# Order of the LSTM steps: runs begun ahead of the preceding run's end, length-1 chunks placed between steps of lengths 2 and 3, and a later tanh of lane 1

### What is the reference?

```python
def _lstm_last(Wih, Whh, bih, bhh, xs):          # xs [N, p, H], zero initial state
    def step(carry, x_t):
        h, c = carry
        g = x_t @ Wih.T + h @ Whh.T + bias
        i, f, gg, o = jnp.split(g, 4, axis=-1)
        c = jax.nn.sigmoid(f) * c + jax.nn.sigmoid(i) * jnp.tanh(gg)
        h = jax.nn.sigmoid(o) * jnp.tanh(c)
        return ((h, c), None)
...
for p in range(1, MAX_SKIP + 1):                 # MAX_SKIP = 4
    nw = Tv // p
    wins = h[:, :nw * p, :].reshape(Bv * nw, p, Hd)
    last = _lstm_last(Wih[p - 1], Whh[p - 1], bih[p - 1], bhh[p - 1], wins)
    idx = jnp.arange(nw) * p + (p - 1)
    h = h.at[:, idx, :].set(last.reshape(Bv, nw, Hd))
```

### What does the change do?

The list of steps becomes an explicit order: the first step of a run of length 2 to 4 comes one or two steps ahead of the preceding run's last one, and the last four length-1 chunks are placed between steps of lengths 2 and 3. For the two runs that are then open at once, the cell and the hidden parts get two buffers each; length-1 steps keep their cell in the I gate's buffer. Waits for a hidden state go by the run's own previous step. ScalarE leaves the tanh of lane 1 of a step with a hidden state, where a first step follows, until behind the I and G gates of lane 0 of that first step.

```diff
@@ -44,17 +44,33 @@
 
 def lane_steps():
 
-    steps = []
+    chunk = {}
     for p, chunks in ((1, 8), (2, 4), (3, 3), (4, 2)):
         windows, w0 = T // p, 0
         for c in range(chunks):
             nw = -(-(windows - w0) // (chunks - c))
-            steps += [(p, w0, nw, t) for t in range(p)]
+            chunk[p, c] = (p, w0, nw)
             w0 += nw
-    return steps
+    order = ((1, 0, 0), (1, 1, 0), (1, 2, 0), (1, 3, 0), (2, 0, 0), (1, 4, 0), (2, 0, 1), (2, 1, 0), (1, 5, 0),
+             (2, 1, 1), (2, 2, 0), (1, 6, 0), (2, 2, 1), (3, 0, 0), (1, 7, 0), (3, 0, 1), (2, 3, 0), (3, 0, 2),
+             (3, 1, 0), (2, 3, 1), (3, 1, 1), (3, 2, 0), (3, 1, 2), (3, 2, 1), (4, 0, 0), (3, 2, 2), (4, 0, 1),
+             (4, 0, 2), (4, 1, 0), (4, 0, 3), (4, 1, 1), (4, 1, 2), (4, 1, 3))
+    return [chunk[p, c] + (t,) for p, c, t in order]
 
 
 STEPS = lane_steps()
+
+
+def before(n):
+
+    p, w0, nw, t = STEPS[n]
+    return STEPS.index((p, w0, nw, t - 1))
+
+
+def turn_of(n):
+
+    p, w0, nw, _ = STEPS[n]
+    return [s[:2] for s in STEPS if s[0] > 1 and s[3] == 0].index((p, w0)) % 2
 
 
 def last_writer(n):
@@ -809,13 +825,13 @@
 
 
         with ExitStack() as ctx:
-            names = ("gi", "gf", "gg", "go", "cell")
+            names = ("gi", "gf", "gg", "go", "cell0", "cell1")
             buf = {n: sb(f"{n}_l", [P, LANES, 512], F32, ctx) for n in names if n not in ("gi", "gf")}
             for k, n in enumerate(("gi", "gf")):
                 buf[n] = l1_room[:, k * 1024:(k + 1) * 1024].rearrange("p (l n) -> p l n", l=LANES)
             buf["tc"], buf["h32"] = buf["gg"], buf["go"]
-            hhi = sb("hhi_l", [P, LANES, 512], F16, ctx)
-            hlo = sb("hlo_l", [P, LANES, 512], F16, ctx)
+            hhi = sb("hhi_l", [P, 2, LANES, 512], F16, ctx)
+            hlo = sb("hlo_l", [P, 2, LANES, 512], F16, ctx)
             NSTEP = len(STEPS)
             RSTEP = recurrent(NSTEP)
             gate_mm = [[count(f"gate_mm{L}_{g}", RSTEP if g == F else NSTEP) for g in range(4)] for L in range(LANES)]
@@ -827,21 +843,12 @@
             h_hi = [count(f"h_hi{L}", NSTEP) for L in range(LANES)]
             h_lo = [count(f"h_lo{L}", NSTEP) for L in range(LANES)]
 
-            def walk_steps(first, second):
-
-
-                for n in range(NSTEP):
-                    starts = STEPS[n][3] == 0
-                    for L in range(LANES):
-                        first(L, n)
-                        if not starts:
-                            second(L, n)
-                    if starts:
-                        for L in range(LANES):
-                            second(L, n)
-
             def width(n):
                 return STEPS[n][2] * LANE_B
+
+            def cell_of(n):
+
+                return "gi" if STEPS[n][0] == 1 else ("cell0", "cell1")[turn_of(n)]
 
             def state(H, L, n):
 
@@ -863,7 +870,7 @@
                         if t == 0 and last_writer(n):
                             pe.wait_ge(h_lo[L].sem, h_lo[L].done(0, last_writer(n)))
                         xs = [state(H, L, n) for H in ((Hhi, Hlo) if p == 1 else (H16hi, H16lo))]
-                        hs = [H[:, L, 0:N] for H in (hhi, hlo)]
+                        hs = [H[:, turn_of(n), L, 0:N] for H in (hhi, hlo)] if t else None
                         order = (I, G, F, O) if t else (I, G, O)
                         WX = WX1[:, :, :] if p == 1 else W16[:, 0, :, p - 2, :]
                         WH = None if t == 0 else W16[:, 1, :, p - 2, :]
@@ -879,11 +886,11 @@
                                 last.then_inc(gate_mm[L][g].sem, 1)
                         if t == 0:
                             return
-                        pe.wait_ge(h_hi[L].sem, h_hi[L].done(0, n))
+                        pe.wait_ge(h_hi[L].sem, h_hi[L].done(0, before(n) + 1))
                         for g in (I, G):
                             mm(WH, g, 0, hs[0])
                             mm(WH, g, 1, hs[0])
-                        pe.wait_ge(h_lo[L].sem, h_lo[L].done(0, n))
+                        pe.wait_ge(h_lo[L].sem, h_lo[L].done(0, before(n) + 1))
                         for g in (I, G):
                             mm(WH, g, 0, hs[1], stop=True).then_inc(gate_mm[L][g].sem, 1)
                         for g in (F, O):
@@ -903,14 +910,14 @@
                             gate_act[L][g].start(act)
                     dst = {I: "gi", F: "gf", G: "gg", O: "go"}
 
-                    def gates(L, n):
+                    def gates(L, n, which):
                         p, _, _, t = STEPS[n]
                         N = width(n)
                         if p > 1:
                             act.wait_ge(unscale_made, 1)
                         act.wait_ge(cell_made[L].sem, cell_made[L].done(0, n))
                         act.wait_ge(h_made[L].sem, h_made[L].done(0, n))
-                        for g in ((I, G, F, O) if t else (I, G, O)):
+                        for g in which:
                             seen = recurrent(n + 1) if g == F else n + 1
                             if g == O:
                                 act.wait_ge(h_lo[L].sem, h_lo[L].done(0, n))
@@ -924,10 +931,28 @@
                     def tanh_cell(L, n):
                         N = width(n)
                         act.wait_ge(cell_made[L].sem, cell_made[L].done(0, n + 1))
-                        nc.scalar.activation(buf["tc"][:, L, 0:N], buf["cell"][:, L, 0:N],
+                        nc.scalar.activation(buf["tc"][:, L, 0:N], buf[cell_of(n)][:, L, 0:N],
                                              ACT.Tanh).then_inc(tanh_made[L].sem, 1)
 
-                    walk_steps(gates, tanh_cell)
+                    late = None
+                    for n in range(NSTEP):
+                        if STEPS[n][3]:
+                            gates(0, n, (I, G, F, O))
+                            tanh_cell(0, n)
+                            gates(1, n, (I, G, F, O))
+                            if n + 1 < NSTEP and STEPS[n + 1][3] == 0:
+                                late = n
+                            else:
+                                tanh_cell(1, n)
+                        else:
+                            gates(0, n, (I, G))
+                            if late is not None:
+                                tanh_cell(1, late)
+                                late = None
+                            gates(0, n, (O,))
+                            gates(1, n, (I, G, O))
+                            tanh_cell(0, n)
+                            tanh_cell(1, n)
 
                 @block.vector
                 def _(dve):
@@ -952,13 +977,13 @@
                         dve.wait_ge(gate_act[L][G].sem, gate_act[L][G].done(0, n + 1))
                         if t == 0:
                             dve.wait_ge(tanh_made[L].sem, tanh_made[L].done(0, n))
-                            nc.vector.tensor_tensor(v["cell"], v["gi"], v["gg"], ALU.mult).then_inc(cell_made[L].sem, 1)
+                            nc.vector.tensor_tensor(v[cell_of(n)], v["gi"], v["gg"], ALU.mult).then_inc(cell_made[L].sem, 1)
                         else:
                             nc.vector.tensor_tensor(v["gi"], v["gi"], v["gg"], ALU.mult).then_inc(terms[L].sem, 1)
                             dve.wait_ge(gate_act[L][F].sem, gate_act[L][F].done(0, recurrent(n + 1)))
-                            nc.vector.tensor_tensor(v["gf"], v["gf"], v["cell"], ALU.mult).then_inc(terms[L].sem, 1)
+                            nc.vector.tensor_tensor(v["gf"], v["gf"], v[cell_of(n)], ALU.mult).then_inc(terms[L].sem, 1)
                             dve.wait_ge(terms[L].sem, terms[L].done(0, 2 * recurrent(n + 1)))
-                            nc.vector.tensor_tensor(v["cell"], v["gi"], v["gf"], ALU.add).then_inc(cell_made[L].sem, 1)
+                            nc.vector.tensor_tensor(v[cell_of(n)], v["gi"], v["gf"], ALU.add).then_inc(cell_made[L].sem, 1)
 
                     def hidden(L, n):
                         p, _, _, t = STEPS[n]
@@ -969,7 +994,7 @@
                                                        ALU.mult).then_inc(h_made[L].sem, 1)
                         dve.wait_ge(h_made[L].sem, h_made[L].done(0, n + 1))
                         if t < p - 1:
-                            h, hi, lo = v["h32"], hhi[:, L, 0:N], hlo[:, L, 0:N]
+                            h, hi, lo = v["h32"], hhi[:, turn_of(n), L, 0:N], hlo[:, turn_of(n), L, 0:N]
                         else:
 
                             h = v["h32"].rearrange("p (w b) -> p w b", b=LANE_B)
@@ -978,7 +1003,16 @@
                         dve.wait_ge(h_hi[L].sem, h_hi[L].done(0, n + 1))
                         nc.vector.tensor_tensor(lo, h, hi, ALU.subtract).then_inc(h_lo[L].sem, 1)
 
-                    walk_steps(cell, hidden)
+                    for n in range(NSTEP):
+                        if STEPS[n][3]:
+                            for L in range(LANES):
+                                cell(L, n)
```

(6 more changed lines are left out.)

### Where does the old version spend its time?

One profiled execution on the slowest core, in us unless ns is written; L12 is line 12 of the kernel. 1 busy time (PEld: TensorE's weight loads), 2 busy tenths in 40 slices (PEclk: granted clock), 3 DMA queues, 4 the chain that ended last, 5 costly groups with the idle time before them and its releaser, 6 DMA issues.

```text
span 846.9 us, 17720 instructions
## 1 busy us (share of the span) xinstructions
PE 757.9 (89%) x6105; PEld 544.9 (64%) x6105; DVE 664.8 (78%) x1558; ACT 625.2 (74%) x1246; POOL 323.1 (38%) x384
## 2 busy tenths in 40 slices
PE   4999978888988899995679999999999999988993
PEld 3999966633344444344457888877778888765762
DVE  6799886987777777776667889888888888873574
ACT  2777757977667776764367888898989888874765
POOL 5375870000000000003612455555555555554766
PEclk9999998999999999996779999999999999996997
DMA  9000000000000000001000000000000000000112
GB/s 332 5 2 1 1 1 1 0 1 0 1 1 1 0 1 1 1 0 57 1 2 2 2 2 1 0 0 0 0 0 0 0 0 0 2 2 1 39 65 98
DMA packets 5960, 13.16 MB, mean 16 GB/s; under 512 B 913, under 2 KB 2194, under 8 KB 5650
## 3 DMA queue, kind: packets, MB, share of 16 engines
q1 hardware_dynamic: 5906, 12.47, 4.1%
HBM read 8.28 MB, written 4.19 MB: 15 GB/s over the span
## 4 chain that ended last, share of the span: by engine, by line
PE 40%; POOL 4%; DVE 3%; ACT 3%; issue 2%; POOLq 0%; ACTq 0%; DVEq 0%
PE ps L1725 7%; PE ps L1736 7%; PE ps L1749 4%; PE ps L1660 3%; PE ps L1719 3%; PE ps L1673 3%; PE ps L1882 2%; PE ps L1698 2%; PE ps L1667 2%; PE ps L1691 2%; PE ps L1703 2%; PE ps L1700 2%; PE ps L1872 2%; ACT y L1387 1%; POOL rs L1217 1%
## 5 line engine op out<-in xcount | busy, mean ns | idle before, releaser
L872 PE MATMUL ps<-room,W 128*128 128x512 f16 (+2 forms) x546 | 119.8, 370 | 10.4 <-ACT go_l L918 10.4
L1299 ACT ACTIVATE prob<-ps,negmax 128x256 f32<-128x256 f32 x256 | 100.6, 485 | 4.6 <-DVE negmax L1451 3.8
L1127 POOL MEMSET V<- 128x16 f16 x4 | 0.4, 204 | 264.2 <-issue 264.2
L872 PEld LDWEIGHTS ps<-room,W 128*128 128x128 f16 x546 | 52.6, 98 | 72.5 <-ACT go_l L918 15.6
L918 ACT ACTIVATE l_room<-ps,bias,gate_unscale 128x512 f32<-128x512 f32 (+2 forms) x82 | 62.1, 758 | 38.2 <-PE ps L872 37.9
L1451 DVE TENSOR_REDUCE negmax<-ps 128x4 f32<-128x1024 f32 x64 | 78.3, 1223 | 12.1 <-PE ps L1725 11.5
L1459 DVE TENSOR_TENSOR probT<-ps,probT 128x512 f16<-128x512 f32 x128 | 82.2, 683 | 5.8 <-ACT probT L1308 5.4
L1308 ACT ACTIVATE probT<-ps 128x512 f16<-128x512 f32 x128 | 69.3, 595 | 10.8 <-PE ps L1736 10.7
L872 PE MATMUL ps<-hhi_l,W 128*128 128x512 f16 (+2 forms) x256 | 68.7, 370 | 8.5 <-DVE hhi_l L977 8.5
L1736 PE MATMUL ps<-ident,prob 128*128 128x128 f32 x512 | 69.2, 279 | 6.2 <-ACT prob L1299 4.2
L968 DVE SCALAR_TENSOR_TENSOR go_l<-go_l,gg_l 128x512 f32<-128x512 f32 (+2 forms) x66 | 44.5, 674 | 27.2 <-ACT gg_l L927 26.6
(11 more groups left out here) (222 smaller groups left out, 2120.4 us busy)
## 6 DMA issues: line engine op xcount, KB each, us to landing
X<-in_x SPq DMA_DIRECT2D x8, 512.0 KB, 8.8
out<-res SPq DMA_DIRECT2D x16, 256.0 KB, 2.0
room<-in_Wih SPq DMA_DIRECT2D x1, 1024.0 KB, 12.5
room<-in_Whh SPq DMA_DIRECT2D x1, 1024.0 KB, 12.7
l_room<-in_rows SPq DMA_DIRECT2D x1, 576.0 KB, 3.3
adjT<-in_adjT SPq DMA_DIRECT2D x1, 256.0 KB, 2.7
adj_sb<-in_adj SPq DMA_DIRECT2D x1, 256.0 KB, 4.4
l_room<-in_W SPq DMA_DIRECT2D x2, 128.0 KB, 3.4
```

Source lines behind the costliest of these rows:

```text
L872: return nc.tensor.matmul(ps[:, 4 * L + g, 0:N], W[:, w, g * P:(g + 1) * P], v, start=start, stop=stop)
L1299: last = nc.scalar.activation(prob[:, s % 2, h, :], scores(s)[:, h, :], ACT.Exp, bias=negmax[:, s % 2, h:h + 1])
```

### What were the times without the change?

| | before |
|---|---|
| median of 3 runs | 848.15 us |
| profiled execution, its own time | 848.74 us |
| span of its trace | 846.9 us |
| TensorE matmuls busy over the span | 757.9 us (89%) |
| VectorE busy | 664.8 us (78%) |
| ScalarE busy | 625.2 us (74%) |
| mean granted TensorE clock | 0.962 |
| first matmul of the LSTM steps | 129.7 us |
| last hidden state of the LSTM steps | 387.81 to 388.50 us |

### Did it help?

New time over old: 0.9836, so faster.

The change takes the kernel from 849.13 us to 835.97 us (medians; the ratio is 0.9836, 95% interval 0.9813 to 0.9859). The profiled execution has a span of 834.5 us against 846.9 us. The four times of each kernel lie in two groups, 847.90 and 848.15 against 850.12 and 850.26 us before, and 833.16 against 835.75 to 836.31 us after.

What follows compares the result with a forecast made beforehand. The prediction took TensorE to bound the LSTM stage, with about 225 us of matmuls in 254 us and about 27 us idle or nearly so. Of these, 11 us stay and 16 us go, giving 832 us, range 825 to 841 us.

Steps and rivals of the forecast that it cites:

- The bound: LSTM stage: TensorE sets the pace; its 1074 matmuls need about 225 us of the 254, about 27 us idle or nearly so.
- The wait for the first hidden state: LSTM stage, second step of nine runs of length 2 to 4: TensorE's wait of 0.95 us, 8.5 us in all, goes everywhere.
- The later tanh: LSTM stage, between runs: lets the O gate come before TensorE needs it; those waits were 13.3 us in 15 places.
- What stays: LSTM stage: of about 27 us that TensorE is idle or nearly so, 11 us stay and 16 us go.
- the three places where two first steps follow each other: LSTM stage: 1.3 us stays at each, as a start takes VectorE about 5 us and TensorE 3.9 us.
- Places with a single first step: LSTM stage, single starts: 1.5 us of lost TensorE time stays in all.
- The two starts behind the front: LSTM stage, two starts behind the first four length-1 steps: 2.2 us of lost TensorE time stays.
- The front four length-1 steps with the low clock: Start of the LSTM stage: 3.3 us stays at the first four length-1 steps, besides some 1.5 us of low clock.
- The length-1 chunks: LSTM stage: eight length-1 steps lose 0.8 us each less the first; the first four's 3.3 us stays.
- The fear on the other side: LSTM stage: late tanh or hidden state blocks next gates, 1.5 us at each of 20 steps, 852 us; slower had 0.03.

### Why was the prediction right, and where its sum was off?

**What made the kernel faster.** The kernel fell from 849.13 us to 835.97 us because TensorE, which sets the pace of the LSTM stage, lost two thirds of its waits there: 13.3 us for the O gate's activation fell to 7.5 us, and 8.5 us for the first hidden state of a run fell to nothing. The stage went from 258.7 us to 244.5 us. Two things did it, each run without the other: other work between a run's first and second step, and a tanh that no longer stands ahead of gates that TensorE waits for. With the new order of steps but the tanh in its old place the stage took 250.5 us and the kernel 841.34 us; with the later tanh in the old order it took 254.6 us and 845.57 us. Both of these kernels had the double buffers of the change, whose own effect was not measured.

**The bound.** The prediction took TensorE as the bound, with some 225 us of matmuls in the stage. That held: the 1074 matmuls were busy for 232.1 us before and 231.7 us after, overlaps at a wait's edge counted, and a stretch that was already full stayed so.

**The wait for the first hidden state.** It was to go everywhere, and it did: nine waits of 0.95 us became none, also in the kernel that had the new order without the later tanh. What stands in the gap is a length-1 chunk for the first three runs of length 2 and the first of length 3, and steps of another run for the rest.

**The later tanh.** It was to bring the O gate before TensorE needs it. It did at nearly every boundary. ScalarE works in the order of its program, and before the change it stood idle for 0.81 us in front of the tanh, waiting for VectorE's cell, with gates ready behind it that TensorE waited for. At one such boundary before, from the idle time to the O gate that ended TensorE's wait of 1.01 us:

```profile
188.92 0.63 ACT L927 ACTIVATE gg_l<-cell_l 128x512 f32<-128x512 f32 x1 [0.81 <-DVE cell_l L961]
...
190.78 0.78 ACT L918 ACTIVATE go_l<-ps,bias,gate_unscale 128x512 f32<-128x512 f32 x1
```

and at one after, with the I and G gates of the next step ahead of the tanh, which then has no idle time before it:

```profile
175.30 0.79 ACT L925 ACTIVATE l_room<-ps,bias,gate_unscale 128x512 f32<-128x512 f32 x1
175.96 0.80 ACT L925 ACTIVATE gg_l<-ps,bias,gate_unscale 128x512 f32<-128x512 f32 x1
176.62 0.65 ACT L934 ACTIVATE gg_l<-cell_l 128x512 f32<-128x512 f32 x1
177.14 0.80 ACT L925 ACTIVATE go_l<-ps,bias,gate_unscale 128x512 f32<-128x512 f32 x1
```

Putting two gate activations of the next step in front of that tanh fills the idle time with the work that is wanted. In the new order this is worth 6.0 us. In the old order it is worth 4.1 us: TensorE comes to the second step sooner and waits there longer for the hidden state, 11.2 us in all instead of 8.5 us.

**What stays.** Some 27 us of TensorE's time in the stage were taken as lost, apart from 1.5 us of low clock at its start; 11 us were to stay and 16 us to go, and 14.2 us went. The step that missed most is the price of 1.3 us at each of the three places where two first steps follow each other. From the timeline, one such cycle, from the second step of one length-2 run to that of the next, took 20.15 us (163.49 to 183.64) for 18.4 us of matmuls (48 and 18 at 0.216 us and 18 at 0.23 us). That is 1.8 us of loss, and 2.0 us in the third place, where part of the work is 464 wide: 5.5 us instead of 3.9. Places with a single first step were put at 1.5 us in all; the stretch behind 223.85 us took 148.4 us up to its last matmul for about 145.9 us of matmuls, so 2.5 us. The two starts behind the front cost 2.5 us instead of 2.2. The front four length-1 steps with the low clock were priced at 4.8 us and took 3.7 us (132.65 to 152.92 for 16.6 us of matmuls); 1.7 us of that is the clock, as the first eight matmuls took 3.55 us at a granted clock of 0.50. Together that is some 2 us more than was forecast. The waits that the trace lists understate each place. In the cycle above it lists one of 0.93 us: a matmul that nothing follows at once is counted as busy for 0.38 us, where the next otherwise starts 0.22 us behind it, and two stalls of some 0.25 us, ahead of 178.00 us and between 179.97 and 180.69 us, are hidden by this.

The kernel's time was forecast as 832 us and came out as 835.97 us. Some 2 us of the difference are the terms above. Another part lies outside the stage: in the profiled execution the stage began 2.9 us later than before, and the part behind it was 1.1 us shorter, so that 14.2 us in the stage made 12.4 us of the span.

**Why that part stays.** A first step takes ScalarE six gate activations and two tanh. With no wait between them that took 5.0 us, measured in a kernel whose tanh and hidden state had buffers of their own; TensorE needs 3.9 us. By an estimate from these two figures, two first steps in a row put ScalarE some 2 us behind. The shared buffers of the gates add to it but are the smaller part: without them the stage took 242.1 us, 2.5 us less, and 5.3 of the 7.5 us of waits remained. The Trainium skill, page "ScalarE: Activation LUTs", section "What ACT_TABLE_LOAD costs", gives 280 ns plus 0.833 ns for each element for an activation with a pointer bias, and some 93 ns more for each further pointer operand. An estimate from these figures gives 0.71 us for a 512-wide gate and 0.80 us for one with its scale read from gate_unscale; the trace agrees to 0.02 us, with 0.69 us and 0.78 us.

**The length-1 chunks.** The prediction treated their placing as neither gain nor loss apart from the starts that it puts side by side. In the change they fill the gap between the first and the second step of four runs, but they are not needed for it: with all eight in front, and the next run's first step in the gap of the length-2 runs, the stage took 243.0 us and the kernel 833.53 us. The placing costs 1.5 us of the stage against that order. A length-1 step among others in front loses 0.9 us, while a pair of first steps between steps with a hidden state loses 1.8 to 2.0 us.

**The fear on the other side.** It was that a tanh or a hidden state put late would block the next step's gates, 1.5 us at each of 20 steps. That is 30 us, which with the 16 us that go would give 862 us and not the 852 us that stand there. The blocking did occur, but small. VectorE waited up to 1.1 us for the tanh, and in 12 places ScalarE's gates waited for VectorE to free their buffer, 0.4 us at the longest and 3.0 us in all (1.5 us in 7 places before). With buffers of their own for the tanh and the hidden state these waits were gone and the stage 2.5 us shorter. ScalarE's longest waits for a cell, 2.0 us at 245.61 and 305.08 us, lie where TensorE has a step of other work, and no wait of TensorE behind 225 us exceeds 0.65 us.

### What carries over to other kernels?

In a chain of recurrent steps, fill the gap between a sequence's first and second step with another sequence's step, and compare for each kind of step what the bounding engine needs with what its helpers need: steps on which the helpers are slower (here 5.0 against 3.9 us) should alternate with those on which they are faster, not stand side by side. On an engine that works in program order, look for the instruction that idles ahead of ready work which the bounding engine waits for, and move that work in front of it. Two such repairs on one boundary should be tried together: here they gave 8.2 and 4.1 us alone and 14.2 us together. Buffers that two of the helpers' results share are worth a look afterwards: without the sharing the stage was 2.5 us shorter again, 242.1 us. That together with all length-1 chunks in front was not run.

### What did the runs show of the hardware?

The LSTM stage began at 129.8 us before and at 132.7 us after, with identical work ahead of it. The difference arises near 18 us. The same eight matmuls of the same shape (line 268 before, line 284 after), first in the kernel before, then after:

```profile
18.71 1.89 PE L268 MATMUL ps<-room 128*128 128x256 f32 x8
```

```profile
19.60 3.62 PE L284 MATMUL ps<-room 128*128 128x256 f32 x8
```

They took twice as long after, 3.62 us against 1.89 us, and the pace became normal at about 23.7 us, where the durations of single matmuls fall from 0.41 to 0.28 us. Before, it was normal from 17.72 us on, where eight 128x128 matmuls took 1.16 us, against 2.07 us after. So in that execution TensorE kept its lower pace, by the ratio of two the lower of its two levels (1.2 and 2.4 GHz), some 6 us longer. The granted clock reads 1.00 in these stretches of both kernels, so it does not show this; the durations do. TensorE had waited for the same inputs in both, and the stretch was also long in the kernels without the later tanh, with all length-1 chunks in front and with buffers of their own, whose stages began at 131.1 to 131.8 us, but not in the one with the later tanh alone (129.7 us). What decides it in one execution or another was not tried, nor is it shown that the two groups of times of each kernel, some 2.5 us apart, come from it. The Trainium skill, page "TensorE: Matmul & The Clock Gate", section "What's actually happening", states that half rate is the default which activity releases, and that the moment of release varies by 500 ns either way. The two durations above agree with a release at different times, but these lie some 6 us apart, and here the measurement decides.

The low clock also shows behind the stage: between 10 and 20 us after its end the granted clock was 0.83 before and 1.00 after, and the part behind the stage took 458.4 us and 457.3 us. Before and after, TensorE had been idle 7.5 us at the stage's end. That the clock makes up the 1.1 us is not shown.
